# A two-layer graph kernel on one core: the softmax turned by small DMAs, a pipeline one stage longer, and own lists for its fill and drain

## The chip, the cores and the metric

The kernel runs on one core of a Trainium2 chip. The metric is the device time of one execution in microseconds (us). Engines are named as in the profile: PE (TensorE, matmuls), PEld (its weight loads), DVE (VectorE), ACT (ScalarE), POOL (GpSimd) and SP (SyncE, which issues every transfer here).

## What is computed

x is 128 graphs of 128 nodes with 256 features, adj is 128 adjacency matrices of 128 x 128. Two layers follow, each on a normalised input and added to x:

```python
h = relu(layernorm(x))                                   # layer 0
q, k = split(h @ W_qk.T); v = h @ W_v.T
w = sum((q @ k.T) / 8 * adj, axis=-1); w = softmax(w over the nodes)
x = x + w * v
h = relu(layernorm(x))                                   # layer 1
sj = (h @ Wv + bv) @ aw[:256]; si = (h @ Wv + bv) @ aw[256:]
alpha = adj * exp(leaky_relu(sj[row] + si[column] + ab, 0.2))
T = alpha / (rowsum(alpha) + 1e-12)
H = (h @ Wk0 + bk0) + (T h @ Wk1 + bk1) + (T T h @ Wk2 + bk2)
x = x + relu(H)
```

The softmax is over the 128 nodes of one graph, which lie on the 128 partitions.

## The kernel before

Two graphs make a pair (G = 2), and 64 pairs go through the kernel. Matmuls of full precision are made of three: each operand is split into a high and a low part (`_hi`, `_lo`), and hi x hi, hi x lo and lo x hi are added up in PSUM. Stages of a pair, with the lines of PE:

- xn0 (x normalised) is transposed on PE (L587), ACT and DVE split it into h0_hi and h0_lo; twelve matmuls of 384 columns give q, k and v in bank A (L572, L577); ACT saves them as qkvs (L370).
- adjs times k goes to the upper part of A (L688); DVE multiplies with q and sums each row into the column wcol (L505).
- The softmax needs that column as a row. PE transposes wcol into bank CC (L717), DVE takes the maximum (wbias, L548), ACT the exponential (wexp, L364), DVE divides (wprob, L467, L469), and PE transposes wprob back into T1 (L595). DVE makes x1s from it (L418) and its statistics (L462).
- xn1 is transposed (L587) and split into h1; twelve matmuls of 258 columns with the third weight give p2 and the two logits in CC; ACT saves p2s and p2_hi, POOL makes p2_lo (L324). PE turns one logit into rows in bank A (L707); ACT takes the exponentials (L387, L388), DVE the maximum (emax, L529) and alpha (L536), ACT the transition tnat (L353).
- tnat is transposed (L648) and split into tt_hi, tt_lo; twelve matmuls of 512 columns with the first two weights fill DD; six of 256 columns apply the transition to p2 (u, L582); ACT and DVE split u into u_hi and u_lo; six more apply it again (L582). DVE adds the bias (hb, L513) and makes the output in place in x1s (L559); SP stores it.

Every engine runs its own list, step by step: in step s it does some stage of pair s + 1, s, s - 1 and so on down to s - 4, and waits on semaphores for the other engines. One function `step` per engine serves all steps. Steps from -2 to 67 are taken; 8 to 59 are a hardware loop of 13 turns with four steps each, and the others are written out, where a stage whose pair doesn't exist is left out (`st.has`). So the fill and the drain of the pipeline have the loop's order, with a few exceptions (`st.filling`). The layer norms of both layers share one set of four small operations on POOL (L288 to L317) a step. The constants of the attention are folded by matmuls (L618 to L623) before the first qkv. xs, adjs and x1s have four slots, qkvs two, h1, p2s and p2_hi one.

Of the kernel before, what the change touches and what calls it, by code (L numbers as in the profile page):

```python
# [8 lines left out]
ALU = mybir.AluOpType  # L32
# [5 lines left out]
P = 128  # L38
G = 2
RING = 4  # L40
EPS = 1e-5
# [4 lines left out]

class Step(namedtuple("Step", "base j pairs peeled")):


    def has(self, off):  # L50
        return not self.peeled or 0 <= self.base + self.j + off < self.pairs

    def pair(self, off):
        return self.base + (self.j + off)

    def slot(self, off):
        return (self.j + off) % RING

    def done(self, off):

        return self.base + (self.j + off + 1)

    def stepped(self, back=0):

        return self.base + (self.j + 1 - FIRST - back)

    def landed(self, off):

        return self.base * (16 // RING) + 16 * ((self.j + off) // RING + 1)

    @property
    def filling(self):

        return self.peeled and self.base + self.j < RING - 1

    def at(self, number):

        return self.peeled and self.base + self.j == number


FIRST = -2


def over_steps(eng, pairs, step):

    last = pairs + 4
    lo, hi = 2 * RING, (pairs - 3) // RING * RING
    for s in range(FIRST, lo):
        step(Step(s // RING * RING, s % RING, pairs, True))
    with eng.Fori(lo // RING, hi // RING) as turn:  # L90
        for j in range(RING):
            step(Step(turn * RING, j, pairs, False))
    for s in range(hi, last):
        step(Step(s // RING * RING, s % RING, pairs, True))


def build(nc, x, adj2, wqk_t, wv_t, w1v_t, w1_bv, w1_aw, w1_ab, w1_wk, w1_bk, out):
# [16 lines left out]
    with ExitStack() as ctx:  # L114
# [6 lines left out]
        def sem(name):  # L121
# [28 lines left out]
        qkvs = sb("qkvs", [P, 2, G, QKV])  # L150


        stats = sb("stats", [P, 2, G, 6])
        carrier = sb("carrier", [P, 1])
        mv = sb("mv", [P, 2, G, 2])
        vareps, rstd = sb("vareps", [P, 2, G]), sb("rstd", [P, 2, G])
        mr, nmr = sb("mr", [P, 2, G]), sb("nmr", [P, 2, G])
        xn0, xn1 = sb("xn0", [P, G, D]), sb("xn1", [P, G, D])
        h0_hi, h0_lo = sb("h0_hi", [P, C, G, N], F32R), sb("h0_lo", [P, C, G, N], F32R)
        h1_hi, h1_lo = sb("h1_hi", [P, C, G, N], F32R), sb("h1_lo", [P, C, G, N], F32R)  # L160
        qak = sb("qak", [P, G, E])
        wcol = sb("wcol", [P, P])
        wbias = sb("wbias", [G, 1])
        wexp = sb("wexp", [G, N])
        wprob = sb("wprob", [P, N])
        wden, wrec = sb("wden", [G, 1]), sb("wrec", [G, 1])
        p2s = sb("p2s", [P, G, PS])
        p2_hi, p2_lo = sb("p2_hi", [P, G, D], F32R), sb("p2_lo", [P, G, D], F32R)
# [17 lines left out]
        T0t = T0[:, 0:G * N].rearrange("p (g n) -> p g n", g=G)  # L186
# [4 lines left out]
        out_done = [sem(f"out_done{r}") for r in range(RING)]  # L191
        w0_in, fold_in, w01_in, w2_in = sem("w0_in"), sem("fold_in"), sem("w01_in"), sem("w2_in")
        consts, consts2 = sem("consts"), sem("consts2")
        fold_done, e_const_ready, w_hi, w_lo = sem("fold_done"), sem("e_const_ready"), sem("w_hi"), sem("w_lo")
        w2_ready, bk_sum_ready = sem("w2_ready"), sem("bk_sum_ready")
        stats0_ready, stats1_ready, xn0_ready, xn1_ready = (
            sem("stats0_ready"), sem("stats1_ready"), sem("xn0_ready"), sem("xn1_ready"))
        mv_ready, vareps_ready, rstd_ready, mr_ready, norm_ready = (
            sem("mv_ready"), sem("vareps_ready"), sem("rstd_ready"), sem("mr_ready"), sem("norm_ready"))
# [4 lines left out]
        wt_done, wbias_ready, wexp_ready = (sem("wt_done"), sem("wbias_ready"),  # L204
                                                        sem("wexp_ready"))
        wrec_ready, wprob_ready, wb_done, x1_ready = (
            sem("wrec_ready"), sem("wprob_ready"), sem("wb_done"), sem("x1_ready"))
# [14 lines left out]
        @block.sync  # L222
        def _(sp):
            def load_x(pair, slot):
                sp.dma_start(xs[:, slot], x_pairs[pair]).then_inc(x_in[slot], 16)

            def load_adj(pair, slot):
                sp.dma_start(adjs[:, slot], adj_pairs[pair]).then_inc(adj_in[slot], 16)

            load_x(0, 0)  # L230
            sp.dma_start(w0_f[:, :, 0:E2], wqk_t.rearrange("(c p) e -> p c e", p=P)).then_inc(w0_in, 16)
            sp.dma_start(w0_f[:, :, E2:QKV], wv_t.rearrange("(c p) e -> p c e", p=P)).then_inc(w0_in, 16)
            load_x(1, 1)
            sp.dma_start(wvt_f[:, :, :], w1v_t.rearrange("(c p) e -> p c e", p=P)).then_inc(fold_in, 16)
            sp.dma_start(aw_f[:, :, :], w1_aw.rearrange("(c p) t -> p c t", p=P)).then_inc(fold_in, 16)
            sp.dma_start(bv_f[:, :], w1_bv[:, :]).then_inc(fold_in, 16)
            sp.dma_start(ab_f[:, :], w1_ab.rearrange("(a o) -> a o", a=1).broadcast_to([P, 1])).then_inc(fold_in, 16)
            load_x(2, 2)
            wk_v = w1_wk.rearrange("k (c p) e -> k p c e", p=P)
            for k in range(2):  # L240
                sp.dma_start(w01_f[:, :, k * D:(k + 1) * D], wk_v[k]).then_inc(w01_in, 16)
            sp.dma_start(bk_f[:, :], w1_bk[:, :]).then_inc(fold_in, 16)
            sp.dma_start(w2_f[:, :, 0:D], wk_v[2]).then_inc(w2_in, 16)
            load_adj(0, 0)

            def step(st):
                if st.has(3) and st.has(0):
                    if st.has(-1):
                        sp.wait_ge(x1_ready, st.done(-1))
                    load_x(st.pair(3), st.slot(3))  # L250
                if st.has(1) and st.has(0):
                    if st.has(-3):
                        sp.wait_ge(alpha_ready, st.done(-3))
                    load_adj(st.pair(1), st.slot(1))
                if st.has(-4):
                    sp.wait_ge(y_ready, st.done(-4))
                    sp.dma_start(out_pairs[st.pair(-4)], x1s[:, st.slot(-4)]).then_inc(out_done[st.slot(-4)], 16)

            over_steps(sp, PAIRS, step)
            for r in range(RING):  # L260
                sp.wait_ge(out_done[r], 16 * (PAIRS // RING))

        @block.gpsimd
        def _(pool):
# [11 lines left out]
            def step(st):  # L276
                if st.at(1):

                    pool.wait_ge(w_hi, 2)
                    pool.tensor_tensor(out=w01_lo[:, :, :], in0=w01_f[:, :, :], in1=w01_hi[:, :, :].bitcast(F32),  # L280
                                       op=ALU.subtract).then_inc(w_lo, 1)
                    pool.wait_ge(w_hi, 3)
                    pool.tensor_tensor(out=w2_lo[:, :, :], in0=w2_f[:, :, :], in1=w2_hi[:, :, :].bitcast(F32),
                                       op=ALU.subtract).then_inc(w_lo, 1)
                if st.has(2) or st.has(-2):

                    pool.wait_ge(mv_ready, st.stepped())
                    pool.tensor_tensor(out=vareps[:, :, :].rearrange("p l g -> p (l g)"),  # L288
                                       in0=mv[:, :, :, 1].rearrange("p l g -> p (l g)"),
                                       in1=eps_c[:, :], op=ALU.add).then_inc(vareps_ready, 1)  # L290
                if st.has(-3):

                    if st.at(3):
                        pool.wait_ge(e_const_ready, 3)
                    pool.wait_ge(p2_saved, st.done(-3))
                    pool.tensor_tensor(out=b1[:, :], in0=p2s[:, :, SI], in1=e_const[:, :].broadcast_to([P, G]),
                                       op=ALU.add).then_inc(b1_ready, 1)
                    pool.wait_ge(b1_ready, st.done(-3))
                    pool.tensor_tensor(out=b2[:, :], in0=b1[:, :], in1=slope_c[:, :],
                                       op=ALU.mult).then_inc(bias_ready, 1)  # L300
                if st.has(2) or st.has(-2):

                    if st.has(1):
                        pool.wait_ge(xn0_ready, st.done(1))
                    if st.has(-3):
                        pool.wait_ge(xn1_ready, st.done(-3))
                    pool.wait_ge(vareps_ready, st.stepped())
                    pool.tensor_tensor(out=rstd[:, :, :].rearrange("p l g -> p (l g)"),  # L308
                                       in0=vareps[:, :, :].rearrange("p l g -> p (l g)"),
                                       in1=mhalf[:, :], op=ALU.pow).then_inc(rstd_ready, 1)  # L310
                    pool.wait_ge(rstd_ready, st.stepped())
                    pool.tensor_tensor(out=mr[:, :, :].rearrange("p l g -> p (l g)"),
# [445 lines left out]
```

## Time and profile before

| | us |
|---|---|
| median of 3 runs | 658.62 |
| lowest, highest | 654.78, 659.13 |
| profiled execution | 656.75 |
| its span in the trace | 655.0 |

Granted clock of TensorE, mean over the span: 0.995. The profile gives for each engine its busy time as a share of the span, and the trace has every instruction with its start. "Idle before" is the time an engine stood still ahead of an instruction, with what released it.

### The profile page before, as it was taken

The numbers are of one execution on the slowest core, as the hardware profiler recorded it, in microseconds if no ns is written. First come the engines' busy times: TensorE is split into PE (matmuls) and PEld (weight loads), VectorE is DVE, ScalarE is ACT, GpSimd is POOL, SyncE is SP. The second block draws the span as 40 slices with busy tenths as digits, with TensorE's granted clock in tenths as the row PEclk, the third lists the DMA queues.
The fourth block names the chain that finished last, engine by engine and source line by source line (L and its number), as shares of the span: only waits on it lengthen the run. The fifth ranks groups of instructions, "written<-read, shape, count | busy, mean of one in ns | idle before, by whom it ended". The sixth has DMA issues, their size and how long they took to land.

```text
span 655.0 us, 14609 instructions
## 1 busy us (share of the span) xinstructions
PE 638.1 (97%) x4272; PEld 590.7 (90%) x4272; DVE 546.9 (83%) x2062; ACT 509.1 (78%) x1220; POOL 214.6 (33%) x476
## 2 busy tenths in 40 slices
PE   7799999999999999999999999999999999999995
PEld 7689999999999999999999999999999999999874
DVE  3678888888888888888888888888888888888874
ACT  3587787888888888878788788888887878888763
POOL 3432332233233233233233323323323323332340
PEclk8999999999999999999999999999999999999999
DMA  6112322222322322222232232222223123222001
GB/s 185 66 47 84 97 66 81 98 73 71 96 80 65 95 89 65 86 96 65 79 96 69 75 96 80 64 96 85 65 90 96 64 80 96 67 77 81 33 33 50
DMA packets 54442, 52.03 MB, mean 79 GB/s; under 512 B 3731, under 2 KB 54422, under 8 KB 54422
## 3 DMA queue, kind: packets, MB, share of 16 engines
q1 hardware_dynamic: 54422, 51.79, 25.6%
q8 instruction: 9, 0.15, 0.1%
q14 instruction: 11, 0.09, 0.0%
HBM read 35.00 MB, written 16.78 MB: 79 GB/s over the span
## 4 chain that ended last, share of the span: by engine, by line
PE 94%; ACT 2%; DVE 1%; SPq 1%; POOL 1%; issue 1%; DMA 1%; DVEq 0%; POOLq 0%; ACTq 0%
PE DD L572 18%; PE DD L582 14%; PE A L572 14%; PE CC L572 9%; PE DD L577 9%; PE T L587 8%; PE A L577 7%; PE CC L577 5%; PE A L688 4%; PE A L707 2%; PE T L648 2%; PE CC L717 1%; PE T L595 1%; DMA bk_f<-w_bk_dram 1%; ACT qkvs L370 0%
## 5 line engine op out<-in xcount | busy, mean ns | idle before, releaser
L288 POOL TENSOR_TENSOR vareps<-mv,eps_c 128x4 f32<-128x4 f32 x68 | 14.1, 207 | 316.8 <-DVE mv L495 316.8
L572 PE MATMUL DD<-w_hi,h_hi 128*128 128x512 f32 x256 | 106.3, 415 | 0.0
L324 POOL TENSOR_TENSOR p_lo<-p2s,p_hi 128x512 fp32r<-128x512 f32 x64 | 76.7, 1198 | 77.6 <-DVE alpha L536 77.6
L572 PE MATMUL DD<-w_lo,h_hi 128*128 128x512 f32 x256 | 101.2, 395 | 0.0
L572 PE MATMUL A<-w_hi,h_hi 128*128 128x384 f32 x256 | 92.7, 362 | 0.0
L370 ACT ACTIVATE qkvs<-A 128x768 f32<-128x768 f32 x64 | 52.0, 812 | 47.7 <-PE A L577 47.7
L572 PE MATMUL A<-w_lo,h_hi 128*128 128x384 f32 x256 | 87.0, 340 | 0.0
L577 PE MATMUL DD<-w_hi,h_lo 128*128 128x512 f32 x256 | 80.3, 394 | 0.0
L587 PE MATMUL T<-ident,xn 128*128 128x128 f32 x512 | 77.7, 274 | 1.9 <-ACT xn L397 1.5
L397 ACT ACTIVATE xn<-x1s,nmr,rstd 128x256 f32<-128x256 f32 x128 | 71.1, 619 | 3.4 <-POOL nmr L317 3.3
L587 PEld LDWEIGHTS T<-ident,xn 128*128 128x128 f32 x512 | 62.1, 141 | 11.9 <-issue 3.1
L577 PE MATMUL A<-w_hi,h_lo 128*128 128x384 f32 x256 | 72.2, 364 | 0.5 <-DVE h_lo L552 0.5
L335 ACT ACTIVATE xn<-xs,nmr,rstd 128x256 f32<-128x256 f32 x128 | 69.4, 593 | 0.0
L308 POOL TENSOR_TENSOR rstd<-vareps,mhalf 128x4 f32<-128x4 f32 x68 | 68.9, 1013 | 0.7
L572 PE MATMUL CC<-w_lo,h_hi 128*128 128x258 f32 x256 | 66.9, 282 | 0.0
L572 PE MATMUL CC<-w_hi,h_hi 128*128 128x258 f32 x256 | 66.8, 283 | 0.0
L387 ACT ACTIVATE e<-A,b 128x128 f32<-128x128 f32 x128 | 47.3, 369 | 24.9 <-PE A L707 24.2
L513 DVE TENSOR_TENSOR hb<-DD,bk_sum 128x256 f32<-128x256 f32 x128 | 53.7, 421 | 12.6 <-PE DD L582 12.6
L482 DVE TENSOR_TENSOR u_lo<-DD,u_hi 128x512 fp32r<-128x512 f32 x64 | 44.3, 692 | 17.7 <-ACT u_hi L373 17.7
L577 PEld LDWEIGHTS DD<-w_hi,h_lo 128*128 128x128 f32 x256 | 48.0, 187 | 11.8
L448 DVE SCALAR_TENSOR_TENSOR h_lo<-T,h_hi 128x512 fp32r<-128x512 f32 x64 | 44.3, 692 | 15.1 <-ACT h_hi L357 13.6
L572 PEld LDWEIGHTS DD<-w_hi,h_hi 128*128 128x128 f32 x256 | 48.1, 188 | 9.4 <-DVE hb L513 0.8
(96 smaller groups left out, 1824.8 us busy)
## 6 DMA issues: line engine op xcount, KB each, us to landing
xs<-x_dram SPq DMA_DIRECT2D x64, 256.0 KB, 2.7
adjs<-adj_dram SPq DMA_DIRECT2D x64, 256.0 KB, 2.7
out_dram<-x1s SPq DMA_DIRECT2D x64, 256.0 KB, 2.2
w_f<-w_wk_dram SPq DMA_DIRECT2D x3, 256.0 KB, 4.7
w_f<-wv_t_dram SPq DMA_DIRECT2D x1, 256.0 KB, 4.6
wvt_f<-w1v_t_dram SPq DMA_DIRECT2D x1, 256.0 KB
w_f<-wqk_t_dram SPq DMA_DIRECT2D x1, 128.0 KB, 2.7
aw_f<-w_aw_dram SPq DMA_DIRECT2D x1, 2.0 KB
```

The lines of the kernel that those rows point to most:

```text
L308: pool.tensor_tensor(out=rstd[:, :, :].rearrange("p l g -> p (l g)"), in0=vareps[:, :, :].rearrange("p l g -> p (l g)"), in1=mhalf[:, :], ...
L324: pool.tensor_tensor(out=p2_lo[:, :, :], in0=p2s[:, :, 0:D], in1=p2_hi[:, :, :].bitcast(F32), op=ALU.subtract).then_inc(p2_lo_ready, 1)
L335: last = act.activation(xn0[:, g], xs[:, st.slot(1), g], ACT.Identity, bias=nmr[:, 0, g:g + 1], scale=rstd[:, 0, g:g + 1])
L370: act.activation(qkvs[:, st.j % 2], A[:, :, 0:QKV], ACT.Copy).then_inc(qkv_saved, 1)
L387: act.activation(e1[:, g], A[:, g, 0:N], ACT.Exp, bias=b1[:, g:g + 1])
L397: last = act.activation(xn1[:, g], x1s[:, st.slot(-2), g], ACT.Identity, bias=nmr[:, 1, g:g + 1], scale=rstd[:, 1, g:g + 1])
L448: dve.scalar_tensor_tensor(out=h1_lo[:, :, :, :].rearrange("p c g n -> p (c g n)"), in0=T1[:, :], scalar=0.0, in1=h1_hi[:, :, :, :].rearra ...
L513: dve.tensor_tensor(out=hb[:, g], in0=DD[:, g, 0:D], in1=bk_sum[:, :], op=ALU.add).then_inc(hb_ready[g], 1)
L572: nc.tensor.matmul(out_, h_hi[:, c, g], w[:, c], start=(c == 0 and n == 0), stop=False)
L577: last = nc.tensor.matmul(out_, h_lo[:, c, g], w_hi_[:, c], start=False, stop=stop and c == C - 1)
L582: return nc.tensor.matmul(out_, t[:, g], v[:, g], start=False, stop=stop, **group)
L587: last = nc.tensor.transpose(out_[:, c, g], src[:, g, c * P:(c + 1) * P], ident[:, :])
```

## The change

- The row of the softmax comes by DMA. For 59 of the 64 pairs SP issues two transfers that copy the column wcol (128 partitions, 4 bytes each) into a row wrow, one per graph, and later two that copy the row wprob into the column wsm. Pairs 0, 1, 2, 3 and 63 (SOFTMAX_ON_PE) keep PE's transposes, which go to bank DD (for pair 63 to bank A).
- The logit rows stay on PE but go to the upper half of T0, the bank of xn0, and the transposed transition moves from T0 to T1.
- The pipeline is a stage longer: the last stages of a pair (u, first_hop, the bias, the output) stand at s - 5. qkvs and h1 have four slots, p2s, p2_hi and the small tiles two, and the output has a tile of its own, ys.
- The four small operations of the layer norm on POOL are done for each layer apart.
- Each engine's step is a new order of named stages, and fill (pairs 0 to 7) and drain (pairs 56 to 63) are written out as lists.

```diff
+FILL = 5
+DRAIN = 2
...
+SOFTMAX_ON_PE = (0, 1, 2, 3, 63)
...
+            def scores_to_rows(p):
...
+                if p.peeled and p.exists(-2):
+                    sp.wait_ge(wexp_ready, p.done(-2))
+                sp.wait_ge(w_ready, p.done())
+                for g in range(G):
+                    sp.dma_start(wrow[g:g + 1, p.slot(2)], wcol[:, p.slot(2), g:g + 1]).then_inc(rows_in, 16)
+
+            def softmax_to_columns(p):
...
+                if p.peeled and p.exists(-2):
+                    sp.wait_ge(x1_ready, p.done(-2))
+                sp.wait_ge(wprob_ready, p.done())
+                for g in range(G):
+                    sp.dma_start(wsm[:, p.slot(2), g:g + 1], wprob[g:g + 1, p.slot(2)]).then_inc(cols_in, 16)
...
+            def step(p):
+                load_adj(p)
+                softmax_to_columns(p.at(-1))
+                scores_to_rows(p)
+                if p.exists(3):
+                    load_x(p.at(3))
+                store_y(p.at(-5))
...
+            def step(p):
+                split_u(p.at(-5))
+                softmax_exp(p.at(-1))
+                split_p2(p.at(-4))
+                save_qkv(p)
+                norm_x1(p.at(-2))
+                split_h0(p.at(1))
+                save_p2(p.at(-3))
+                split_h1(p.at(-2))
+                transition(p.at(-4))
+                split_transition(p.at(-4))
+                exps(p.at(-3))
+                norm_x(p.at(2))
...
+            def step(p):
+                edge_weights(p.at(-4))
+                score_bias(p.at(-1))
+                split_u(p.at(-5))
+                softmax(p.at(-1))
+                statistics0(p.at(2))
+                row_norm(p.at(-4))
+                add_bias(p.at(-5), 0)
+                add_bias(p.at(-5), 1)
+                moments0(p.at(2))
+                make_y(p.at(-5))
+                split_h0(p.at(1))
+                scores(p)
+                split_h1(p.at(-2))
+                make_x1(p.at(-1))
+                split_transition(p.at(-4))
+                statistics1(p.at(-1))
+                edge_max(p.at(-3))
+                moments1(p.at(-1))
...
+            def step(p):
+                qkv_hi(p, 0)
+                qkv_lo(p, 0)
+                qkv_second(p)
+                transpose_xn0(p.at(1))
+                first_hop(p.at(-5), 0)
+                first_hop(p.at(-5), 1)
+                third_weight(p.at(-3))
+                transpose_xn1(p.at(-2))
+                adjacency_k(p)
+                first_weights(p.at(-4), 0)
+                logits_to_rows(p.at(-3))
+                transpose_transition(p.at(-4))
+                first_weights(p.at(-4), 1)
+                second_hop(p.at(-4))
...
```

How this moves the instructions, at three places. First PE, in the loop, around the two transposes that go. Before, the stretch from the adjacency matmul to the 512-column matmuls (CC<-ident,wcol is the score column, T<-ident,wprob the softmax row):

```order
L688 MATMUL A<-qkvs,adjs 128x64 x2
L595 MATMUL T<-ident,wprob 128x128
L582 MATMUL DD<-u_hi,tt_hi 128x256
L582 MATMUL DD<-u_hi,tt_lo 128x256
L582 MATMUL DD<-u_lo,tt_hi 128x256
L582 MATMUL DD<-u_hi,tt_hi 128x256
L582 MATMUL DD<-u_hi,tt_lo 128x256
L582 MATMUL DD<-u_lo,tt_hi 128x256
L707 MATMUL A<-ident,p2s 128x128 x2
L599 REGISTER_ALU
L587 MATMUL T<-ident,xn 128x128 x4
L717 MATMUL CC<-ident,wcol 128x128
```

And now the loop's stretch from the transposes of xn1 to those of the transition:

```order
L1023 MATMUL T<-ident,xn 128x128 x4
L1066 MATMUL A<-qkvs,adjs 128x64 x2
L1010 MATMUL DD<-w_hi,h_hi 128x512
L1010 MATMUL DD<-w_lo,h_hi 128x512
L1010 MATMUL DD<-w_hi,h_hi 128x512
L1010 MATMUL DD<-w_lo,h_hi 128x512
L1014 MATMUL DD<-w_hi,h_lo 128x512 x2
L1090 MATMUL T<-ident,p2s 128x128 x2
L1117 MATMUL T<-ident,tnat 128x128 x2
```

No transpose of wprob or wcol stands in the loop any more; the u matmuls have moved ahead, behind the transposes of xn0, and between the adjacency matmul and the logit rows stand the first six of the 512-column matmuls.

Second DVE, in the loop. Before, from alpha of pair s - 3 to the softmax of pair s - 1 (wbias is the maximum that waits for PE's L717):

```order
L536 SCALAR_TENSOR_TENSOR alpha,rsum<-emax,adjs 128x128 x2
L541 TENSOR_SCALAR rsum<-rsum 128x2
L544 RECIPROCAL rinv<-rsum 128x2
L548 TENSOR_REDUCE wbias<-CC 2x1
L552 SCALAR_TENSOR_TENSOR h_lo<-T,h_hi 128x512
L559 SCALAR_TENSOR_TENSOR x1s<-hb,x1s 128x512
L448 SCALAR_TENSOR_TENSOR h_lo<-T,h_hi 128x512
L455 TENSOR_TENSOR tt_lo<-T,tt_hi 128x256
L462 BN_STATS stats<-x1s 128x6 x2
L467 RECIPROCAL wrec<-wden 2x1
L469 TENSOR_SCALAR wprob<-wexp,wrec 2x128
```

Now, from alpha of pair s - 4 on:

```order
L838 SCALAR_TENSOR_TENSOR alpha,rsum<-emax,adjs 128x128 x2
L776 REGISTER_ALU
L778 TENSOR_REDUCE wbias<-wrow 2x1
L751 TENSOR_TENSOR u_lo<-DD,u_hi 128x512
L787 RECIPROCAL wrec<-wden 2x1
L789 TENSOR_SCALAR wprob<-wexp,wrec 2x128
L703 BN_STATS stats<-xs 128x6 x2
```

The maximum is the second stage of the step, reads a row in SBUF in place of bank CC, waits for DMAs in place of PE, and u_lo stands right behind it.

Third SP, one step of the loop as it is now, with what each row waits for (before, a step had the three large transfers alone):

```order
L254 ISA [waits alpha_ready]
L254 DMA adjs<-adj_dram 128x2x256
L272 DMA wsm<-wprob 128x1x1 [waits wprob_ready]
L272 DMA wsm<-wprob 128x1x1
L261 REGISTER_ALU
L263 DMA wrow<-wcol 1x128x1 [waits w_ready]
L263 DMA wrow<-wcol 1x128x1
L249 ISA [waits x1_ready]
L249 DMA xs<-x_dram 128x2x256
L276 ISA [waits y_ready]
L276 DMA out_dram<-ys 128x2x256
```

Four small transfers have come between the load of the adjacency and the load of x.

## Rows read from the trace of the kernel before

**Rows 1.** The page, part 1: busy us, share of the span, instructions

```profile
PE 638.1 (97%) x4272; PEld 590.7 (90%) x4272; DVE 546.9 (83%) x2062; ACT 509.1 (78%) x1220; POOL 214.6 (33%) x476
```

**Rows 2.** Stretches of the span: busy us of each engine, clock, DMA share

```profile
core 0: us, PE busy (x) PEld busy (x) DVE busy (x) ACT busy (x) POOL busy (x), PEclk, DMA share, GB/s
8.20:39.70 31.50, 25.54 (x135) 21.87 (x136) 18.07 (x83) 17.65 (x37) 13.37 (x25) 0.89 0.28 91
39.70:620.29 580.59, 580.59 (x3958) 543.10 (x3958) 504.05 (x1912) 471.25 (x1138) 189.25 (x421) 1.00 0.26 80
```

**Rows 3.** Timeline of PE in one step: start us, us, instruction

```profile
306.01 0.55 PE L688 MATMUL A<-qkvs,adjs 128*128 128x64 f32 x4
306.40 0.28 PE L595 MATMUL T<-ident,wprob 128*128 128x128 f32 x1
...
306.64 0.28 PE L582 MATMUL DD<-u_hi,tt_lo 128*128 128x256 f32 x1
306.75 0.28 PE L582 MATMUL DD<-u_lo,tt_hi 128*128 128x256 f32 x1
...
307.23 0.38 PE L707 MATMUL A<-ident,p2s 128*128 128x128 f32 x2
...
307.88 0.27 PE L717 MATMUL CC<-ident,wcol 128*128 128x128 f32 x1
307.91 0.48 PE L572 MATMUL DD<-w_hi,h_hi 128*128 128x512 f32 x1
308.23 0.39 PE L572 MATMUL DD<-w_lo,h_hi 128*128 128x512 f32 x1
308.45 0.40 PE L572 MATMUL DD<-w_hi,h_hi 128*128 128x512 f32 x1
```

**Rows 4.** Groups by line and shape, DVE: busy us, mean ns, idle before

```profile
L418 DVE SCALAR_TENSOR_TENSOR x1s<-qkvs,T,xs 128x256 f32<-128x256 f32 x128 | 56.3, 482 | 0.0
...
L462 DVE BATCH_NORM_STATS2 stats<-x1s 128x6 f32<-128x256 f32 x128 | 47.6, 414 | 0.0
...
L448 DVE SCALAR_TENSOR_TENSOR h_lo<-T,h_hi 128x512 fp32r<-128x512 f32 x64 | 44.3, 692 | 15.1 <-ACT h_hi L357 13.6
...
L529 DVE TENSOR_TENSOR emax<-e 128x256 f32<-128x256 f32 x64 | 27.2, 425 | 15.9 <-ACT e L388 15.9
...
L455 DVE TENSOR_TENSOR tt_lo<-T,tt_hi 128x256 fp32r<-128x256 f32 x64 | 27.2, 424 | 1.0 <-ACT tt_hi L360 0.2
```

**Rows 5.** The page, part 6, DMA issues: count, KB, median us to landing

```profile
xs<-x_dram SPq DMA_DIRECT2D x64, 256.0 KB, 2.7
...
out_dram<-x1s SPq DMA_DIRECT2D x64, 256.0 KB, 2.2
```

**Rows 6.** The page, part 3: packets, MB, share of 16 engines

```profile
q1 hardware_dynamic: 54422, 51.79, 25.6%
```

**Rows 7.** Timeline of SP's queue in the same step

```profile
300.40 0.37 SPq L228 DMA_DIRECT2D adjs<-adj_dram  x1
```

**Rows 8.** Timeline of PE in the fill

```profile
12.14 0.45 PE L572 MATMUL A<-w_hi,h_hi 128*128 128x384 f32 x1
...
17.94 0.41 PE L572 MATMUL A<-w_hi,h_hi 128*128 128x384 f32 x1
...
23.00 0.41 PE L572 MATMUL A<-w_hi,h_hi 128*128 128x384 f32 x1
...
30.14 1.09 PE L587 MATMUL T<-ident,xn 128*128 128x128 f32 x4 [1.16 <-ACT xn L397]
...
39.72 0.63 PE L587 MATMUL T<-ident,xn 128*128 128x128 f32 x4
```

**Rows 9.** Timeline of PE in the drain

```profile
620.29 0.60 PE L587 MATMUL T<-ident,xn 128*128 128x128 f32 x4
...
650.10 0.39 PE L582 MATMUL DD<-u_hi,tt_hi 128*128 128x256 f32 x1 [1.41 <-DVE u_lo L482]
...
650.80 0.28 PE L582 MATMUL DD<-u_lo,tt_hi 128*128 128x256 f32 x1
```

More of the change, by code:

```diff
@@ L223, in _ @@
         def _(sp):
[L224 to L232, printed above, removed]
@@ L240, in _ @@
[L240 to L257, printed above, removed]
@@ L260, in _ @@
+            over_pairs(sp, PAIRS, fill, step, drain)
             for r in range(RING):
@@ new lines, in softmax_exp, with transition @@
+            def softmax_exp(p):
+                act.wait_ge(wbias_ready, p.done())
+                if p.exists(-1):
+                    act.wait_ge(wprob_ready, p.done(-1))
+                rows = rows_bank(p)[0] if p.number(*SOFTMAX_ON_PE) else wrow[:, p.slot(2)]
+                act.activation(wexp[:, :], rows, ACT.Exp, bias=wbias[:, :], scale=1.0,
+                               accum_out=wden[:, :]).then_inc(wexp_ready, 1)
+            def transition(p):
+                act.wait_ge(rinv_ready, p.done())
+                if p.exists(-1):
+                    act.wait_ge(tt_done, p.done(-1))
+                for g in range(G):
+                    last = act.activation(tnat[:, g], alpha[:, g], ACT.Copy, scale=rinv[:, g:g + 1])
+                last.then_inc(t_ready, 1)
@@ L403, in _ @@
+            over_pairs(act, PAIRS, fill, step, drain)
         @block.vector
@@ new lines, in make_x1 @@
+            def make_x1(p):
+                if p.number(*SOFTMAX_ON_PE):
+                    dve.wait_ge(wb_done, p.nth(SOFTMAX_ON_PE))
+                    w = rows_bank(p)[1][:, 0:G]
+                else:
+                    dve.wait_ge(cols_in, p.turned(SOFTMAX_ON_PE, 32))
+                    w = wsm[:, p.slot(2)]
+                if p.exists(-RING):
+                    dve.wait_ge(y_ready, p.done(-RING))
+                for g in range(G):
+                    last = dve.scalar_tensor_tensor(out=x1s[:, p.slot(), g], in0=qkvs[:, p.slot(), g, E2:QKV],
+                                                    scalar=w[:, g:g + 1], in1=xs[:, p.slot(), g],
+                                                    op0=ALU.mult, op1=ALU.add)
+                last.then_inc(x1_ready, 1)
@@ L566, in _ @@
+            over_pairs(dve, PAIRS, fill, step, drain)
         @block.tensor
@@ new lines, in scores_to_rows, with softmax_to_columns @@
+            def scores_to_rows(p):
+                pe.wait_ge(w_ready, p.done())
+                if p.exists(-1) and p.exists(1):
+                    pe.wait_ge(wexp_ready, p.done(-1))
+                nc.tensor.transpose(rows_bank(p)[0], wcol[:, p.slot(2)], ident[:, :]).then_inc(wt_done, 1)
+            def softmax_to_columns(p):
+                pe.wait_ge(wprob_ready, p.done())
+                if p.exists(-1) and p.exists(2):
+                    pe.wait_ge(x1_ready, p.done(-1))
+                nc.tensor.transpose(rows_bank(p)[1], wprob[:, p.slot(2)], ident[:, :]).then_inc(wb_done, 1)
```

1264 lines of the change are left out of this document (864 added, 400 removed).

## Prediction

> **What bounds the kernel now.** I read the busy shares first, then stretches of the span, then TensorE's timeline inside one step. The page has PE at 97%, DVE at 83%, ACT at 78%, POOL at 33% [rows 1]. The stretches show where the 97% comes from: from 39.70 to 620.29 us PE is busy all of 580.59 us at clock 1.00, while the stretches before and behind are not full [rows 2]. That middle is 60 steps (from the transposes of xn at 39.72 to those at 620.29 [rows 8, 9]), so a step takes 580.6/60 = 9.68 us. In it DVE has 504.05/60 = 8.40 us of work, ACT 7.85, POOL 3.15. So the kernel is PE's list of instructions, end to end, and only two things shorten it: fewer PE instructions in a step, or fewer holes at the two ends. All 64 pairs at 9.68 are 619.3 us; the span of 655.0 has 35.7 more. Of these 8.2 lie before the first transpose [rows 2], 3.9 behind the last matmul (650.80 + 0.28 to 655.0 [rows 9]) and 2.1 are the fold of the weights (up to 12.14 [rows 8]; it starts at 10.1). About 21.5 us are holes in fill and drain.
>
> **Term 1: two transposes leave each step.** For 59 of 64 pairs the transposes at L595 (wprob) and L717 (wcol) go. The price is not their 0.28 us duration, since PE overlaps them. From the first record of L688 at 306.01 to the second matmul of L582 at 306.64 there are five short instructions (four of L688, one L595) and one matmul whose pitch alone is 0.11 (306.64 to 306.75): 0.52/5 = 0.10 us each. From L707 at 307.23 to 308.23 there are seven short ones (two L707, four L587, one L717) and one 512-column matmul of pitch 0.22 (308.23 to 308.45): 0.78/7 = 0.11 [rows 3]. So the two are worth 0.21 us. Bounds: the start to start of L717 alone, 0.03 (307.88 to 307.91), gives 0.06 for two; the full duration 0.28 gives 0.56. I take 0.21, since it explains both whole groups. The other PE instructions of a step are the same in number and shape, in another order. The step becomes 9.47 us, and 59 x 0.21 = 12.5 us go.
>
> **Does anything else then set the step?** ACT needs 7.85 and DVE 8.40 of 9.47, plus one more 0.06 us memset on DVE (an estimate; the old one is in the 8.40). POOL gets a second chain of four small operations, since layer 0 and layer 1 are normalised apart; even if it doubled all its 3.15 us it would stay under 9.47. I laid the new loop out with these durations. PE's order is qkv (2.1), xn0 (0.43), first_hop (0.71), third_weight (1.43), xn1 (0.43), adjacency_k (0.41), first_weights (1.40), logits and transition (0.44), first_weights (1.40), second_hop (0.71); the pitches are those of [rows 3], 0.23 us for 512 columns, 0.12 for 256, 0.11 for a short one, and qkv's twelve matmuls have the 2.1 us that these leave of 9.68. ACT starts split_u when the step begins plus 0.4 us, DVE runs in the order below. The tightest meetings are u_lo (ACT then DVE, ready near 1.6, wanted at 2.5), xn1 (ready near 4.0, wanted at 4.7), tnat (6.6 against 7.1) and h1_lo (6.75 against 7.1). Each has 0.3 us or more, so I cost the reordering at nothing; what hides it is that slack. If a DVE row came 0.5 us late, h1_lo would hold transpose_transition and each step would grow by what is over.
>
> **Term 2: the DMAs.** A step gets four small DMAs on SP, two wrow<-wcol and two wsm<-wprob. SP's queue is busy 0.37 us for an issue [rows 7]; seven in place of three are 2.6 us of 9.47. What is queued behind the waits matters: SP stands at w_ready with load_x and store_y behind it, and at wprob_ready with scores_to_rows behind it. By the layout these come at 2.0 and 6.1 us of the step and load_x's own x1_ready at 7.6, so nothing comes out later than its own wait would have it. No run shows a transfer of 4-byte elements. The nearest rows are 256 KB transfers that land 2.2 and 2.7 us after issue [rows 5]; from below the price is nothing. I take 2.5.
>
> The loop that could bind is: scores (DVE), two issues, landing L, score_bias, and DVE's list back to the next scores. DVE's part is its 8.40 less what lies outside the piece: h1_lo 0.69, x1s 0.88, statistics of x1s 0.74, emax 0.42, tt_lo 0.42 [rows 4], so at most 5.2 us. The loop takes 0.75 + L + 5.2 = 6.0 + L; with L = 2.5 it is 8.5 and hidden. It passes 9.47 at L = 3.5. The other turn, wprob to x1s, has 6.7 - 2.0 = 4.7 us for issue and landing, and its transfer stands behind the adjacency load issued 1.3 us earlier; it lands near 5. Both cost nothing.
>
> The Trainium skill ("DMA: Bandwidth & Descriptors", Rules for kernel authors) says that an access with a strided last dimension becomes one descriptor per element, and warns that turning data with a rearranged plain DMA is many times slower than a proper one. By that rule each small DMA has 128 pieces. The same page (Why a DMA increments its semaphore by 16) says a transfer spreads over the largest number of engines up to 16 that divides the slowest dimension of both sides; with 128 on both sides that is 16. No run here shows either yet.
>
> From rows: the queue's 54422 packets took 25.6% of 16 engines' 655 us, so 49 ns each [rows 6]. If each element is a packet, 512 more in a step cost each of 16 engines 1.6 us, and the DMA share rises from 0.26 [rows 2] to about 0.42: still hidden.
>
> **Term 3: the ends.** Fill: PE waits for the fold's data and then folds before the first qkv, which starts at 12.14; the next starts are at 17.94 and 23.00, 5.06 us per pair for about 3.1 us of work, and the first transposes of xn1 start 1.16 us late at 30.14 [rows 8]. The new list puts qkv of pair 0 ahead of the fold (about 2.5 us) and other pairs' work into the gaps. The pace of qkv, save, adjacency_k and scores through bank A stays near 5 us per pair, so by my layout the fifth pair's qkv starts at about 30.5 and the loop at about 39.5, where before the same work stands done at 46. I take 6 us, bounds 2 and 9. Drain: from 620.29 to the last matmul the old loop still goes step by step and leaves some 10 us of holes; the last is 1.41 us before L582 at 650.10, waiting for u_lo [rows 9]. That one stays. The new list has qkv of pair 63 ahead of five pairs' weights; I count 43 us of PE work from pair 62's qkv against some 33 us for pair 63's chain of waits, so work covers the chain. I take 5 us, bounds 0 and 8. The tail of 3.9 us stays. One stage more in the pipeline moves work from fill to drain and adds none.
>
> **Sum.** 12.5 + 6 + 5 = 23.5 us off the profiled execution's 656.75 (span 655.0): 633.3, a span near 631.5. The median of the runs shown, 658.62, is 1.9 above that execution, so I say 634.0.
>
> **Rivals.**
> A: the ends give little, because ACT or DVE bind there (by my count of its new list ACT has some 31 us of work before its loop): only term 1 and 1 to 5 us of term 3, or a step that keeps 0.1 us of waits. That gives 640 to 650. For: ACT works on more pairs at once in the new fill. Against: in the old one it is busy only 17.65 of 31.5 us [rows 2].
> B, the other sign: rows land late. Place: score_bias, second on DVE's step, with u_lo, softmax and all else behind it, and PE's first_hop waiting for u_lo. Each us of L beyond 3.5 adds 57 us. It eats terms 1 and 3 at 23.5/57 = 0.4 beyond, so it decides from L = 3.9; at L = 5 the time is 634 + 85 = 719. For: 4-byte pieces are unlike anything in the trace. Against: the 256 KB transfers land in 2.7 with far more bytes.
> C: the elements all run on one engine. The skill's rule above speaks against it. By the 49 ns packet one DMA is then 6.3 us and four are 25 us a step, and the time would be over 1,400 us.
> D: no change. PE's transposes were hidden in the weight loads of their neighbours (0.03 apiece, 3.5 us in all) and the ends keep their holes: 653 to 658.
>
> **Chances.** Forecast (625 to 640) 0.60, A 0.17, D 0.08, B 0.12, C 0.03. The range leaves out B, C and D: 625 to 650. Within 1% (6.6 us, about what a measurement of this kernel can tell from no change) I put 0.09: D and a sliver of B. Slower 0.13, faster 0.78.
>
> **What would show it.** Right: full steps of 9.47 us, PE never waiting in the loop, wrow's DMAs landing under 3.5 us, the loop's first qkv near 39.5. Wrong: DVE idle before L778 for a DMA (B), PE idle before first_hop, a DMA share over 0.6 (C), or steps of 9.6 us with no named wait (D).

## The result, and the profile after

| | before | after |
|---|---|---|
| median, us | 656.70 (4 runs, 654.57 to 659.13) | 637.43 (4 runs, 637.20 to 637.79) |
| ratio of the medians | | 0.9706 (0.9662 to 0.9750) |
| span of the profiled execution | 655.0 | 635.6 |
| mean granted clock | 0.995 | 0.999 |

The kernel is faster by 19.3 us, where 23.5 were forecast; the time was forecast at 634.0, in a range of 625 to 640. The span fell by 19.4. First the page of the kernel after: busy shares (part 1, to hold against [rows 1]), the queue of the transfers (part 3, [rows 6]), and the DMA issues with their median time to landing (part 6, [rows 5]).

```profile
PE 621.4 (98%) x4154; PEld 576.3 (91%) x4154; DVE 547.7 (86%) x2120; ACT 497.2 (78%) x1221; POOL 285.9 (45%) x718
...
q1 hardware_dynamic: 88406, 51.93, 29.4%
...
xs<-x_dram SPq DMA_DIRECT2D x64, 256.0 KB, 2.9
...
wrow<-wcol SPq DMA_DIRECT2D x118, 0.5 KB, 2.0
...
wsm<-wprob SPq DMA_DIRECT2D x118, 0.5 KB, 2.0
```

PE is still the bound; POOL has 71 us more work, which nobody waits for in the loop. The small transfers land after 2.0 us, sooner than the 256 KB ones. Next, stretches of the kernel after (columns as in [rows 2]), cut where the first qkv matmul of pairs 5, 6 and 62 starts.

```profile
8.16:40.20 32.04, 28.61 (x187) 25.48 (x187) 25.20 (x113) 25.17 (x57) 18.08 (x45) 1.00 0.34 100
40.20:50.89 10.69, 9.96 (x66) 8.89 (x65) 8.31 (x31) 7.31 (x20) 4.23 (x11) 1.00 0.19 31
50.89:581.67 530.78, 530.78 (x3586) 496.13 (x3585) 475.75 (x1849) 430.62 (x1066) 246.84 (x616) 1.00 0.30 84
581.67:635.60 53.93, 46.06 (x288) 39.97 (x286) 35.89 (x121) 30.94 (x79) 14.58 (x32) 0.98 0.15 45
```

From pair 6 to pair 62 are 56 steps: 530.78/56 = 9.478 us a step, where it was 9.676 [rows 2]. 9.47 was forecast. The first step in the loop's order (pair 5), 40.20 to 50.89, is 1.2 us longer. PE's timeline shows its one hole, DVE's the reason, and SP's where the row comes from:

```profile
43.59 0.39 PE L1018 MATMUL DD<-u_hi,tt_hi 128*128 128x256 f32 x1 [0.71 <-DVE u_lo L751]
```

```profile
42.66 0.27 DVE L778 TENSOR_REDUCE wbias<-wrow 2x1 f32<-2x128 f32 x1 [2.04 <-DMA wrow<-wcol]
```

```profile
39.07 2.09 SPq L263 DMA_DIRECT2D wrow<-wcol  x2
```

That is the only wait of the whole execution for a row; pair 4's scores are ready just before the loop, and the row comes too late for the order of the first step. It is late for a second reason: this first pair of issues takes 2.09 us where a later one takes 1.16. Its second issue takes 1.48 us, and 1.77 and 1.88 in the two controls below. No run shows why. In the middle of the loop the same instruction has no wait behind its name. DVE's timeline, then SP's of the same step:

```profile
303.78 0.69 DVE L741 SCALAR_TENSOR_TENSOR h_lo<-T,h_hi 128x512 fp32r<-128x512 f32 x1
304.38 0.87 DVE L802 SCALAR_TENSOR_TENSOR x1s<-qkvs,wsm,xs 128x256 f32<-128x256 f32 x2
...
307.51 0.27 DVE L778 TENSOR_REDUCE wbias<-wrow 2x1 f32<-2x128 f32 x1
```

```profile
299.87 1.17 SPq L272 DMA_DIRECT2D wsm<-wprob  x2
303.89 1.16 SPq L263 DMA_DIRECT2D wrow<-wcol  x2
305.45 0.38 SPq L249 DMA_DIRECT2D xs<-x_dram  x1
```

Two small issues hold SP's queue for 1.16 us, so 0.58 each, not the 0.37 taken from [rows 7]. The fill and the drain, against [rows 8] and [rows 9], PE's timeline:

```profile
9.60 0.41 PE L1010 MATMUL A<-w_hi,h_hi 128*128 128x384 f32 x1 [0.78 <-ACT h_hi L494]
...
12.22 0.95 PE L1157 MATMUL CC<-aw_f,wvt_f 128*128 128x2 f32 x8
...
14.24 0.41 PE L1010 MATMUL A<-w_hi,h_hi 128*128 128x384 f32 x1
...
40.20 0.33 PE L1010 MATMUL A<-w_hi,h_hi 128*128 128x384 f32 x1
...
630.67 0.39 PE L1018 MATMUL DD<-u_hi,tt_hi 128*128 128x256 f32 x1 [1.41 <-DVE u_lo L751]
...
631.37 0.28 PE L1018 MATMUL DD<-u_lo,tt_hi 128*128 128x256 f32 x1
```

qkv of pair 0 starts at 9.60 with the fold behind it, where it was 12.14 with the fold ahead. The first qkv in the loop's order is at 40.20 (39.5 forecast). The last wait, 1.41 us for u_lo, stayed, and so did the 3.95 us behind the last matmul.

**Where 19.4 us of span went.** PE's work of 64 pairs: 64 x 9.676 = 619.3 before; after, 64 x 9.478, and 0.2 more for each of the five pairs that keep their two transposes, 607.6. That is 11.7 us. The rest of the span was 35.7 and is 28.0: the ends gave 7.7.

### The profile page after: what moved, and what is told of

Read it like the earlier page. It is cut to its first block and busy times, and to the rows that moved or that the text cites. A ratio compares the mean times of both kernels' runs of the same rounds, so it can differ in the third digit from the quotient of the medians.

```text
span 635.6 us, 16303 instructions
## 1 busy us (share of the span) xinstructions
PE 621.4 (98%) x4154; PEld 576.3 (91%) x4154; DVE 547.7 (86%) x2120; ACT 497.2 (78%) x1221; POOL 285.9 (45%) x718
## 2 busy tenths in 40 slices
DMA packets 88428, 52.18 MB, mean 82 GB/s; under 512 B 37715, under 2 KB 88406, under 8 KB 88406
## 3 DMA queue, kind: packets, MB, share of 16 engines
q1 hardware_dynamic: 88406, 51.93, 29.4%
## 5 line engine op out<-in xcount | busy, mean ns | idle before, releaser
L1010 PE MATMUL DD<-w_hi,h_hi 128*128 128x512 f32 x256 | 111.3, 435 | 0.0
L1010 PE MATMUL A<-w_hi,h_hi 128*128 128x384 f32 x256 | 86.2, 337 | 0.8 <-ACT h_hi L494 0.8
L381 POOL TENSOR_TENSOR b<-p2s,e_const 128x2 f32<-128x2 f32 x64 | 12.2, 191 | 143.9 <-ACT p2s L542 143.9
L528 ACT ACTIVATE tt_hi<-T 128x256 fp32r<-128x256 f32 x64 | 24.5, 383 | 63.5 <-PE T L1117 63.5
L477 ACT ACTIVATE xn<-xs,nmr,rstd 128x256 f32<-128x256 f32 x128 | 71.0, 619 | 0.9 <-POOL nmr L353 0.9
L486 ACT ACTIVATE xn<-x1s,nmr,rstd 128x256 f32<-128x256 f32 x128 | 69.2, 591 | 1.5 <-POOL nmr L371 1.5
L360 POOL TENSOR_TENSOR var<-mv,eps_c 128x2 f32<-128x2 f32 x64 | 14.7, 230 | 123.1 <-DVE mv L729 123.1
L1014 PE MATMUL A<-w_hi,h_lo 128*128 128x384 f32 x256 | 65.5, 337 | 0.0
L1014 PEld LDWEIGHTS DD<-w_hi,h_lo 128*128 128x128 f32 x256 | 48.0, 188 | 11.7
L1010 PEld LDWEIGHTS DD<-w_lo,h_hi 128*128 128x128 f32 x256 | 48.5, 190 | 5.6
L542 ACT ACTIVATE p2s<-CC 128x516 f32<-128x516 f32 x64 | 38.4, 600 | 19.2 <-PE CC L1014 19.2
```

The source lines that it names most:

```text
L360: pool.tensor_tensor(out=var1[:, r], in0=mv1[:, r, :, 1], in1=eps_c[:, 0:G], op=ALU.add).then_inc(var1_ready, 1)
L381: pool.tensor_tensor(out=b1[:, :], in0=p2s[:, p.slot(2), :, SI], in1=e_const[:, :].broadcast_to([P, G]), op=ALU.add).then_inc(b1_ready, 1)
L477: last = act.activation(xn0[:, g], xs[:, p.slot(), g], ACT.Identity, bias=nmr0[:, p.slot(2), g:g + 1], scale=rstd0[:, p.slot(2), g:g + 1])
L486: last = act.activation(xn1[:, g], x1s[:, p.slot(), g], ACT.Identity, bias=nmr1[:, p.slot(2), g:g + 1], scale=rstd1[:, p.slot(2), g:g + 1])
L528: act.activation(tt_hi[:, :, :], T1t, ACT.Copy).then_inc(tt_hi_ready, 1)
L542: act.activation(p2s[:, p.slot(2)], CC[:, :, 0:PS], ACT.Copy).then_inc(p2_saved, 1)
```

## The experiments

Each starts from the kernel after and was timed beside the kernel before on the same chip. The controls, the kernel after itself, gave 638.3 us (span 636.8, ratio 0.9706) beside the spare transposes, the softmax on PE and the drain in loop order, and 637.97 (span 636.1, ratio 0.9714) beside the last three. The row on PE, the late rows, the late columns and the fold ahead ran on another chip, without a control of their own; there the kernel before took as long (median 656.75, against 656.88 beside the first control), so they are held against 638.3.

> The changed kernel itself, as the control beside which the other kernels of this group are read. Every theory: 637 us, span about 635.6, steps of 9.48 us in the loop.

> The changed kernel again, as the control of this group. Every theory: 637 to 638 us.

### Two spare transposes in each step

```diff
+            def spare(p, out_):
+                if p.exists(-6) and p.exists(2):
+                    nc.tensor.transpose(out_, ident[:, :], ident[:, :])
...
+                spare(p, T0[:, 0:N])
...
+                spare(p, T1[:, D:D + N])
```

> The changed kernel with two spare transposes of the identity put back on TensorE in each step, for pairs 6 to 61 (56 pairs): one ahead of the transposes of xn0, one ahead of those of the transition, results unused. Nothing waits for them. Theory (what the change gains in the loop is the occupation of PE by two short instructions, 0.10 to 0.11 us each): steps of 9.68 us instead of 9.48, the time up by 56 x 0.20 = 11 us, to 648. Rival (their occupation was hidden beside the neighbours, 0.03 each, and the step got shorter through the new order): steps of 9.48 to 9.54, the time up by 0 to 3.5 us.

Measured 650.89 us (ratio 0.9896, 0.9872 to 0.9920), span 649.1, 12.3 over the control's. These are 112 transposes in 56 steps: 12.3/112 = 0.11 us each. PE's timeline, the transposes of xn0 in two steps that follow each other:

```profile
558.40 0.60 PE L1027 MATMUL T<-ident,xn 128*128 128x128 f32 x4
...
568.11 0.60 PE L1027 MATMUL T<-ident,xn 128*128 128x128 f32 x4
```

The step is 9.71 us; in the control the same pair of rows stands at 556.44 and 565.91, 9.47. Term 1's price is right, and rival D, transposes that hide in their neighbours' weight loads, is out for this loop.

### The whole softmax, or its row alone, back on PE

```diff
-SOFTMAX_ON_PE = (0, 1, 2, 3, 63)
+SOFTMAX_ON_PE = (0, 1, 2, 3) + tuple(range(5, 61)) + (63,)
...
-                logits_to_rows(p.at(-3))
-                transpose_transition(p.at(-4))
+                logits_to_rows(p.at(-3), p)
+                transpose_transition(p.at(-4), p.at(-1))
```

> The changed kernel with the softmax turned by TensorE for pairs 5 to 60 too: the score column is transposed into the lower half of T0 just ahead of the logit rows, the softmax row into the upper half of T1 just ahead of the transposed transition; no DMA for these pairs. On VectorE the output (ys) moves behind the low part of h1, and x1s behind the low part of the transition. So this is the longer pipeline with the new lists, without the DMAs. Theory (the DMAs are worth the two transposes and nothing else, the ends are worth their own gain): steps of 9.68 us, 648 to 649 us, still 8 us under the kernel before. Rival (the DMAs also loosen waits of the loop, or the ends give nothing by themselves): steps over 9.8 us, 655 us or more. What could blur it is x1s coming about 0.7 us later in the step.

Measured 677.33 (ratio 1.0299, 1.0275 to 1.0324), slower than before, 29 us over what I expected. PE's waits (us in total, times, longest), and its timeline:

```profile
PE T L1032 <- ACT wexp L522: 14.7, 54, 0.7
```

```profile
552.08 0.63 PE L1032 MATMUL T<-ident,xn 128*128 128x128 f32 x4 [0.15 <-ACT wexp L522]
...
562.63 0.63 PE L1032 MATMUL T<-ident,xn 128*128 128x128 f32 x4 [0.64 <-ACT wexp L522]
```

The row needs a bank. In this kernel it lies in T0, so the next pair's xn0 must wait until ACT has read it; the column lies in T1 behind the transition, so in DVE's list x1s had to move behind tt_lo, and wbias and wexp came later with it. The two rows above are 10.55 us apart; from the first qkv matmul of pair 6 (50.81) to that of pair 62 (620.51) a step is 10.17 us on average. My expectation counted the two transposes and not the chain through the banks. To take the two apart I put only the row on PE and left the column to its DMA, with x1s in its old place:

```diff
+ROWS_ON_PE = (0, 1, 2, 3) + tuple(range(5, 61)) + (63,)
...
+                if q and q.rows_on_pe():
+                    scores_to_rows(q)
```

> The changed kernel with only the score row turned by TensorE for pairs 5 to 60 (into the lower half of T0, ahead of the logit rows); the way back to a column stays with the DMAs, and VectorE's order is that of the changed kernel. It splits the run with both on TensorE, whose step is over 10 us. Theory (that run was slowed by x1s, which had to wait for its bank T1 until the transition was read, not by the score row): steps of 9.59 us, the time up by 56 x 0.11 = 6 us, to 644. Rival (the row in bank T0 holds up the transposes of xn0 by itself, through wexp): steps of 9.8 us or more, 655 us or more.

Measured 645.65 (ratio 0.9829, 0.9796 to 0.9861), the step 9.61 (the first of the xn0 rows to the second below), and no wait for wexp. One transpose is +0.14 us here and the row's bank costs nothing as long as x1s stands early. So in this order of work the 39 us of the first kernel are mostly the way back to the column together with the later x1s that its bank asks for; no run moved x1s alone.

```profile
543.95 0.60 PE L1034 MATMUL T<-ident,xn 128*128 128x128 f32 x4
...
553.56 0.60 PE L1034 MATMUL T<-ident,xn 128*128 128x128 f32 x4
```

### Rows late, columns late

One more small transfer goes ahead of the two, into an unused tile, and SP waits for it; so the row (or the column) starts a landing later.

```diff
+                sp.dma_start(late[0:1, :], wcol[:, p.slot(2), 0:1]).then_inc(late_in, 16)
+                sp.wait_ge(late_in, p.turned(SOFTMAX_ON_PE, 16))
```

> The changed kernel with one more small DMA ahead of the two wrow<-wcol of each pair, whose landing SP waits for: the score rows come about 2.1 us later, and TensorE's list is untouched. Theory (there is a loop of scores, issues, landing, score_bias and VectorE's list back to scores; in the profile it takes 0.6 + 2.0 + 5.6 = 8.2 us of 9.48, so 1.2 us of lateness are free and the rest costs): steps of 10.3 us, the time up by 57 x 0.8 = 46 us, to 684; VectorE idle for the DMA before the maximum in every step. Rival (the landing is far from any loop that binds): up by 0 to 3 us.

Measured 667.88 (ratio 1.0163, 1.0119 to 1.0206), 30 us over the control, two thirds of the 46 expected. DVE's waits, and PE's timeline:

```profile
DVE wbias L782 <- DMA wrow<-wcol: 54.5, 59, 3.9
DVE stats L707 <- DMA xs<-x_dram: 23.3, 56, 2.5
```

```profile
540.56 0.60 PE L1027 MATMUL T<-ident,xn 128*128 128x128 f32 x4
...
550.33 0.60 PE L1027 MATMUL T<-ident,xn 128*128 128x128 f32 x4
...
560.38 0.60 PE L1027 MATMUL T<-ident,xn 128*128 128x128 f32 x4
```

The loop that rival B describes exists: all 59 rows are waited for, the load of x queued behind SP's wait comes late too, and the steps above are 9.8 and 10.05 us (9.90 on average from pair 6, at 54.08, to pair 62, at 608.74). It adds up nearly as the prediction wrote it: DVE's part, 303.77 to 308.90 in this trace, is 5.13 us (5.2 in the prediction), the extra transfer has landed at 310.87 (1.97), the second issue comes 0.58 later and lands after 2.0: 9.7. My expectation had taken 5.6 for DVE's part.

A step of 10.0 should show half a us of idle PE. Stretch 340.51 to 400 has 59.17 of 59.49 us busy. Set beside the control's step row by row, the start of the adjacency_k matmuls is 0.29 late, the next matmul 0.40, and the tnat transposes bring it to 0.57; but these holes lie under modelled ends, and no wait is named. A PE at 99% can hold a hidden 5%: only start to start shows it.

The same edit for the column, on wprob's transfer:

> The changed kernel with one more small DMA ahead of the two wsm<-wprob of each pair, whose landing SP waits for: the softmax column comes about 2.1 us later. Theory (in the profile wprob is ready at 299.7, the columns land at about 302.4 and x1s starts at 304.4, so 2 us are free): steps of 9.5 us, the time up by 0 to 6 us. Rival (SP's waits in order, or this turn as much as the other, bind): steps of 10.3 us, up by 40 us or more.

Measured 640.02 (ratio 0.9746, 0.9714 to 0.9777), 2 over the control. DVE's waits name the column only four times; steps stay 9.47.

```profile
DVE x1s L806 <- DMA wsm<-wprob: 4.3, 4, 2.5
```

In the middle, at the same step as above, SP issues the column's transfers at 301.55, where the kernel after has 299.87, and x1s starts at 304.33 without a wait. So the row's turn is the tight one; the column's had at least 1.7 us to spare.

### Twice as many small transfers

Four more a step, from ident into an unused tile.

```diff
+                for g in range(2 * G):
+                    sp.dma_start(more[g:g + 1, :], ident[:, g:g + 1]).then_inc(more_in, 16)
```

> The changed kernel with four more small DMAs in each step from 5 on (a column of the identity into a row that nothing reads), issued by SP between the softmax's two pairs and waited for by nothing but SP a step later: their number is doubled. Theory (issues and DMA engines have room: SP's queue 4 x 0.58 us of issues in a step of 9.48, DMA share 0.30): up by 0 to 1 us. Rival (the small pieces clog the queue, so that rows or x come late): up by 10 us or more.

Measured 637.99 (ratio 0.9718, 0.9690 to 0.9746) beside 637.97. SP's timeline and a stretch of 100 us in the loop:

```profile
301.71 2.45 SPq L307 DMA_DIRECT2D more<-ident  x4
```

```profile
300.00:400.00 100.00, 100.00 (x682) 93.54 (x680) 90.41 (x349) 81.05 (x199) 46.88 (x116) 1.00 0.32 82
```

The DMA share is 0.32, the kernel after has 0.30 in the same stretch. Neither the transfers' engines nor SP's queue is at a limit with eight small transfers a step.

### The drain in the loop's order

The loop's order is kept to the end, with stages of missing pairs left out, and pair 63 by DMA.

```diff
-    for s in range(hi, pairs - DRAIN):
+    for s in range(hi, pairs + 5):
...
-    drain([Pair(hi, s - hi, pairs, True) for s in range(pairs - 2 * RING, pairs)])
```

> The changed kernel with the drain's own lists taken away: from pair 60 on each engine goes on with its step in the loop's order, leaving out stages whose pair doesn't exist, as the kernel before does; pair 63 gets its softmax by DMA like the others. Theory (the drain's lists are worth what I forecast against the old drain, 5 us, or the 3 us that the profile shows, and the old order would be worse still with one stage more): the time up by 5 to 12 us. Rival (the drain is set by the latency of the last pair, whatever the order): up by 0 to 2 us.

Measured 641.72 (ratio 0.9749, 0.9723 to 0.9775): 3.4 over the control, 4.1 in the span, between theory and rival. PE's waits name u_lo six times, where the control has it three times:

```profile
PE DD L1022 <- DVE u_lo L755: 7.8, 6, 1.4
```

Not all of this is the drain. Pair 6 starts at 53.59 here and at 52.01 in the control, so 1.6 of the 4.1 us stand ahead of it, where the edit changes nothing. In the fill of this execution PE stood 0.69 us for adjs and then 0.91 us for the scores, and behind that the granted clock fell to its lower level:

```profile
26.00:28.00 2.00, 2.00 (x9) 2.00 (x8) 0.99 (x7) 1.47 (x5) 1.27 (x4) 0.50 0.30 103
```

From the first qkv matmul of pair 62 to the end the two traces have 56.5 and 54.0 us. So the drain's list, with pair 63's transposes, is worth 2.5 us by the traces, against 5 forecast.

### The fold ahead of the first qkv

```diff
+                fold_logit_weights()
+                fold_constants()
...
-                fold_logit_weights()
...
-                fold_constants()
```

> The changed kernel with both folds of the attention constants ahead of the first qkv on TensorE, where the kernel before has them. Theory (2.5 us of the fill's gain come from this one move, since pair 0 opens a chain that the fill follows): the time up by 2 to 2.5 us, to 639.5; the first qkv at 12.1 instead of 9.6. Rival (the fill is bound by the pace of later work, and the move is made good there): up by 0 to 0.5 us.

Measured 643.78 (ratio 0.9796, 0.9764 to 0.9828): 5.5 over the control, 5.6 in the span, more than twice what was expected. PE's timeline, then stretches:

```profile
10.47 1.49 PE L1157 MATMUL CC<-aw_f,wvt_f 128*128 128x2 f32 x8 [1.53 <-DMA bk_f<-w_bk_dram]
...
13.89 0.69 PE L1010 MATMUL A<-w_hi,h_hi 128*128 128x384 f32 x1
...
46.59 0.33 PE L1010 MATMUL A<-w_hi,h_hi 128*128 128x384 f32 x1
```

```profile
8.00:20.00 12.00, 9.53 (x43) 8.24 (x41) 2.50 (x15) 3.65 (x7) 2.56 (x8) 0.72 0.36 104
```

The granted clock is 0.72 over these 12 us. At the lower level (1.2 GHz) for part of them, PE lost (1 - 0.72) x 12 = 3.4 us of full-speed time; with the fold's own 2.0 (10.09 to 12.14 before) that is the 5.5. The first qkv in the loop's order starts at 46.59 here and at 41.03 in the control, 5.6 later, so all of it is lost in the fill. The control has 1.00 in the same 12 us. The kernel before, its fold and then two stretches of its fill:

```profile
10.09 1.05 PE L618 MATMUL DD<-aw_f,wvt_f 128*128 128x2 f32 x8 [1.23 <-DMA bk_f<-w_bk_dram]
```

```profile
14.00:16.00 2.00, 2.00 (x9) 1.90 (x8) 0.25 (x3) 0.22 (x1) 1.38 (x3) 0.50 0.00 0
...
30.00:32.00 2.00, 1.86 (x8) 1.89 (x9) 0.11 (x1) 0.74 (x2) 0.00 (x0) 0.50 0.23 81
```

It was twice at the lower level in its fill. Before the first fall PE had stood 1.23 us for the fold's data, in this experiment 1.53; before the second it had stood 1.16 us for xn [rows 8]. In the profiled execution of the kernel after no hole behind 8.16 is over 0.78 us, and the clock is 1.00; the drain's run above has the same fill and shows a fall behind a hole of 0.91.

### Closing the hole of pair 4, and one in the drain

Pair 4's row goes over PE as those of pairs 0 to 3 do; in the second kernel two stages of the drain change places on ACT as well (the transition and the p2 split of pair 63), and PE transposes pair 63's transition ahead of pair 62's first_hop.

```diff
+ROWS_ON_PE = (0, 1, 2, 3, 4, 63)
...
-                scores_to_rows(p[4])
...
+                pe.wait_ge(exps_ready, 2)
+                pe.wait_ge(h0_lo_ready, 6)
+                scores_to_rows(p[4])
```

> The changed kernel with the score row of pair 4, the first that goes by DMA, turned by TensorE (into the lower half of T0 at the fill's end). In the profile VectorE waits 2.0 us for this first DMA, and TensorE then 0.7 us for u_lo and a little for what follows; step 5 takes 10.7 us instead of 9.5. Theory (that hole is due to the first DMA's landing): the time down by 1.0 to 1.2 us, to 636.5. Rival (fill work of VectorE or ScalarE stands behind it anyway): down by 0 to 0.3 us.

> The kernel with pair 4's row on TensorE, and in the drain the transposed transition of pair 63 ahead of first_hop of pair 62 on TensorE, tnat of pair 63 ahead of p2_hi on ScalarE, which fills a piece of one of the two holes of 1.41 us. Theory: another 0.2 to 0.4 us down. Rival: no difference, or up by 0.3 us, since tnat comes when TensorE would go on with first_hop.

Measured 637.26 (ratio 0.9705, 0.9677 to 0.9733) and 637.26 (0.9709, 0.9680 to 0.9739), beside 637.97. The first step's wait for u_lo is gone from PE's list (2.8 us in 2 waits are left):

```profile
PE DD L1018 <- DVE u_lo L751: 2.8, 2, 1.4
```

The first step takes 9.58 us (40.83 to 50.41) in the first of the two, and 11.09 (40.29 to 51.38) in the control beside it: the hole is closed, and 1.5 us came back there. The medians and the spans (635.4 against 636.1) show 0.7 of it. In the trace the first qkv starts 0.34 us later than in the control, a start that differs as much between executions of one kernel (9.60, 10.28 and 9.71 in the kernel after and its controls), and the fill behind it is 0.2 longer. The drain's swap gave nothing that these medians show.

## Why the prediction was right, and where not

**Term 1 was right.** Two transposes were costed at 0.21 us; the step fell by 0.198, and one spare transpose costs 0.11. 12.5 us were forecast, 59 x 0.198 = 11.7 came. The new order, costed at nothing, held too: no wait of PE in 56 steps.

**Term 2 was right, with two sizes off on the safe side and one on the other.** A row lands in 2.0 us (2.5 taken). An issue holds SP 0.58 us (0.37 taken). A packet costs less than 49 ns: 88406 - 54422 = 33984 packets are 236 transfers of 144 each, and (0.294 x 635.6 - 0.256 x 655.0) x 16 / 33984 is some 9 ns; the DMA share rose to 0.30, not 0.42. I had taken 49 ns from packets of loads and stores with far more bytes. Rival C is out, though not by the 2.0 us alone: 144 packets of 9 ns would take one engine 1.3 us and not 6.3. The packets themselves show it. The 144 of the wrow transfer issued at 303.89 start between 305.06 and 305.26, up to 13 are under way at once, and their times add up to 1.24 us, so they were not one engine's, one after another. The Trainium skill ("DMA: Bandwidth & Descriptors", Rules for kernel authors) has one descriptor per element for a strided last dimension; the counts agree, with 128 of a transfer's 144 packets for its elements. Its warning that a plain DMA with a rearranged access is many times slower than the hardware's own transpose names no size. At 512 bytes the time to landing is shorter than a 256 KB load's 2.9, and no run here has that transpose beside it.

**Rival B's bound stands.** The loop is 6.0 + L by the prediction; 9.7 is worked out from the parts of the late-row run, and 9.90 on average was measured there. The prediction's sum has both issues in it, but L is counted from the second issue's start, so only the first stands ahead of it. With L = 2.0 that is 0.58 + 2.0 + 5.1 = 7.7 of 9.48.

**Term 3 failed: the ends are the term that was mis-sized.** The prediction took 6 us for the fill and 5 for the drain, 11, and 7.7 came. That is 3.3 of the 4.1 us that the span's gain lacks; 0.8 is term 1.

Fill: the work that stood done at 46.2 before stands done at 40.20, which is the 6 us, but the first step in the loop's order gives 1.2 back, since "nothing comes out later than its own wait would have it" was laid out for a full loop and not for its first step, where pair 4's row goes by DMA and SP issues it only at 39.07, with a second issue that takes 1.48. The 6 us also have another make-up than the sum says. It counted 2.5 for qkv ahead of the fold and the rest for filled gaps, and left the clock out, though [rows 2] had 0.89 in that row: (1 - 0.89) x 31.5 = 3.5 us of full-speed time. The experiment with the fold ahead lost 5.5 us by one move, and the traces show the fall of the clock as 3.4 of it. So of the fill's gain nearly all is qkv first and a clock that stays up, and it is in part luck that the forecast's 6 came out; the pace of 5.06 us per pair [rows 8] hardly changed (14.24 to 19.16 is 4.92). That is the part of rival A that came true: the gaps at the ends gave little, and the time ended nearer A's 640 than the forecast's 634.

Drain: 7.7 less 4.8 leaves 2.9, and the undone list costs 2.5 in its trace. The forecast took 5 out of "some 10 us of holes", a size that no row shows. Before, PE is idle for 5.0 of the 30.8 us from 620.29 to its last matmul, so 5 would have been all of it. The 21.5 us of holes in both ends were a remainder as well; the stretches show 6.0 in the fill (31.50 - 25.54, [rows 2]) and 5.0 in the drain. The forecast also assumed that work covers the chain of waits, but two waits of 1.41 us for u_lo remain, at 624.35 and 630.67. The stretch before, then the first of the two waits:

```profile
620.29:651.08 30.79, 25.81 (x148) 19.82 (x146) 21.08 (x58) 17.05 (x43) 9.52 (x18) 1.00 0.10 35
```

```profile
624.35 0.39 PE L1018 MATMUL DD<-u_hi,tt_hi 128*128 128x256 f32 x1 [1.41 <-DVE u_lo L751]
```

**What the clock is worth.** The mean granted clock differs between executions of one kernel, and the span with it. The recorded executions of the kernel before go from 0.985 (span 659.6) to 1.000 (652.7). The three of the kernel after and its controls with 1.000 have spans of 635.3, 635.5 and 636.1. So with the clock up in both, the change is still worth some 17 us, and some 2 of the 19.4 are clock; that is an estimate, since only one execution before had 1.000.

**What stays open.** Why the clock fell in the fill is shown only as far as it goes with the fold's place. No run took the wait for the fold's data away alone, and the fall in the drain's run came without that wait. Why the second small issue is slow is open, and the two waits for u_lo in the drain stand.

## What to carry to other kernels

When one engine is busy from end to end, price its short instructions by the pitch of a whole group of neighbours, not by their duration or by the start to start of one pair; here that hit 0.11 us. A small DMA that turns a column is cheap if its result is wanted more than issue, landing and the consumer's own list later: write that loop down as a sum, and look for the steps at the seam of fill and loop where the slack isn't there yet. Read the granted clock of the fill before costing a reorder there, and in more than one execution: here 2.0 us of work moved ahead of the first qkv cost 5.5.

## What was not expected of the hardware

- 128 elements of 4 bytes move between partitions in 2.0 us (1.9 to 3.1), at some 9 ns of one engine's time per packet, and eight such transfers a step cost the kernel nothing.
- Such an issue holds SP's queue for 0.58 us, a 256 KB one for 0.38; the second one of all took 1.48, 1.77 and 1.88 us in three traces.
- PE's busy share hid half a us of waiting per step of 10.0 us in the late-row kernel.
- The clock was at its lower level for some 7 us of the 31.5 in the kernel before ((1 - 0.89) x 31.5 / 0.5, [rows 2]), and for none of the fill after: over the span the mean rose from 0.995 to 0.999. In another execution of the same fill, in the drain's run, it did fall.
